# An adaLN layer's kernel: gate convolution on TensorE, tap read stepped, feed-forward transposes by DMA

## What was changed

In the attention part, the gate half of the convolution moves to TensorE: GpSimd builds four diagonal 128x128 fp32 matrices per group from the taps, and four fp32 matmuls of 512 columns, one per tap at shifted offsets, write the convolved gate over psZg; ScalarE then takes the SiLU straight from PSUM. The gate's tap pass on ScalarE and its three passes on VectorE are gone. The remaining fourth tap of the values now reads PSUM with a step of two and writes in order. The gate's input projection is issued in the middle of the tail's work. In the feed-forward part, the transposes on TensorE and their evictions on ScalarE are replaced by two transposing DMAs per unit, of 128x1024 and 128x4096 two-byte elements, issued by SyncE; VectorE subtracts the 1536 beforehand, in passes of its own.

```diff
--- before.py
+++ after.py
@@ -305,7 +305,7 @@
...
-            cg_sb = [sb(f"cg{i}", (128, T), F32, SA) for i in range(2)]
+            dg_sb = [sb(f"dg{i}", (128, 4 * 128), F32, SA) for i in range(2)]
...
@@ -471,12 +473,25 @@
                 e.wait_ge(a_zg, G + 1)
                 if G >= 2:
                     e.wait_ge(v_cv, G - 1)
+                    e.wait_ge(p_gc, G - 1)
                 for zb, k in ((zv_sb[G % 2], oc), (zg_sb[G % 2], 8 + oc)):
                     e.tensor_copy(out=zb[:, 0:3], in_=halo[:, 3 * k:3 * k + 3])
                 e.drain()
                 for zb, k in ((zv_sb[G % 2], oc), (zg_sb[G % 2], 8 + oc)):
                     e.tensor_copy(out=halo[:, 3 * k:3 * k + 3], in_=zb[:, T:T + 3])
                 e.drain().then_inc(g_hal, 1)
+
+            def ag_diag(e, G):
+                oc = G % 8
+                if G >= 2:
+                    e.wait_ge(p_gc, G - 1)
+                for d in range(4):
+                    i = e.tensor_scalar(out=dg_sb[G % 2][:, d * 128:(d + 1) * 128],
+                                        in0=ident[:],
+                                        scalar1=wcv_sb[:, (8 + oc) * 4 + d:
+                                                       (8 + oc) * 4 + d + 1],
+                                        scalar2=None, op0=ALU.mult)
+                i.then_inc(g_dg, 1)
...
@@ -491,6 +506,7 @@
                 e.wait_ge(pre_v, 1)
                 for g in range(-3, NG):
                     if g + 3 < NG:
+                        ag_diag(e, g + 3)
                         ag_halo(e, g + 3)
                     if g >= 0:
                         ag_carry(e, g)
@@ -585,10 +601,6 @@
                         out=two(cv_sb[b][:]), in0=dei(zv_sb[b][:, d:d + T]),
                         scalar=wcv_sb[:, oc * 4 + d:oc * 4 + d + 1],
                         in1=two(cv_sb[b][:]), op0=ALU.mult, op1=ALU.add)
-                    e.scalar_tensor_tensor(
-                        out=two(cg_sb[b][:]), in0=dei(zg_sb[b][:, d:d + T]),
-                        scalar=wcv_sb[:, (8 + oc) * 4 + d:(8 + oc) * 4 + d + 1],
-                        in1=two(cg_sb[b][:]), op0=ALU.mult, op1=ALU.add)
...
@@ -731,17 +743,20 @@
                     e.wait_ge(v_poly, G - 1)
                     e.wait_ge(v_cv, G - 1)
                 e.copy(out=zv_sb[b][:, 3:3 + T], in_=psZv[:])
-                e.activation(out=cv_sb[b][:].rearrange("p (r j) -> p j r", r=2),
-                             in_=psZv[:].rearrange("p (j r) -> p j r", r=2),
+                e.activation(out=two(cv_sb[b][:]), in_=dei(psZv[:]),
                              func=AF.Identity, scale=wcv_sb[:, oc * 4 + 3:oc * 4 + 4],
                              bias=col(cbv_sb, oc)).then_inc(a_zv, 1)
                 e.wait_ge(p_zg, G + 1)
-                e.copy(out=zg_sb[b][:, 3:3 + T], in_=psZg[:])
-                e.activation(out=cg_sb[b][:].rearrange("p (r j) -> p j r", r=2),
-                             in_=psZg[:].rearrange("p (j r) -> p j r", r=2),
-                             func=AF.Identity,
-                             scale=wcv_sb[:, (8 + oc) * 4 + 3:(8 + oc) * 4 + 4],
-                             bias=col(cbv_sb, 8 + oc)).then_inc(a_zg, 1)
+                if G >= 2:
+                    e.wait_ge(p_gc, G - 1)
+                e.copy(out=zg_sb[b][:, 3:3 + T], in_=psZg[:]).then_inc(a_zg, 1)
+
+            def aa_gate(e, G):
+                e.wait_ge(p_gc, G + 1)
+                if G >= NGATE:
+                    e.wait_ge(p_op, 8 * ((G - NGATE) // 8 + 1))
+                e.activation(out=two(gate[G % NGATE][:]), in_=dei(psZg[:]), func=AF.Silu,
+                             bias=col(cbv_sb, 8 + G % 8)).then_inc(a_gate, 1)
...
@@ -769,10 +784,6 @@
                 e.drain()
                 e.activation(out=tb[:], in_=phi[b][:], func=AF.Copy, bias=MAGIC) \
                     .then_inc(a_t, 1)
-                if G >= NGATE:
-                    e.wait_ge(p_op, 8 * ((G - NGATE) // 8 + 1))
-                e.activation(out=gate[G % NGATE][:], in_=cg_sb[b][:], func=AF.Silu) \
-                    .then_inc(a_gate, 1)
...
@@ -819,6 +830,7 @@
                     if 0 <= g + 1 < NG:
                         aa_sincos(e, g + 1)
                     if 0 <= g + 2 < NG:
+                        aa_gate(e, g + 2)
                         aa_phi(e, g + 2)
...
@@ -870,12 +882,25 @@
                     i = e.matmul(psZv[:], win_bf[fc][:, oc * 128:(oc + 1) * 128],
                                  h_bf[fc][:], start=(fc == 0), stop=(fc == 7))
                 i.then_inc(p_zv, 1)
+
+            def ap_zg(e, G):
+                oc = G % 8
+                if oc == 0:
+                    e.wait_ge(a_hf, 4 * (G // 8 + 1))
                 if G:
-                    e.wait_ge(a_zg, G)
+                    e.wait_ge(a_gate, G)
                 for fc in range(8):
                     i = e.matmul(psZg[:], win_bf[fc][:, D + oc * 128:D + (oc + 1) * 128],
                                  h_bf[fc][:], start=(fc == 0), stop=(fc == 7))
                 i.then_inc(p_zg, 1)
+
+            def ap_gc(e, G):
+                e.wait_ge(g_hal, G + 1)
+                e.wait_ge(g_dg, G + 1)
+                for d in range(4):
+                    i = e.matmul(psZg[:], dg_sb[G % 2][:, d * 128:(d + 1) * 128],
+                                 zg_sb[G % 2][:, d:d + T], start=(d == 0), stop=(d == 3))
+                i.then_inc(p_gc, 1)
...
@@ -947,18 +972,24 @@
                     if 0 <= g - 1 < NG:
                         ap_w(e, g - 1)
                     if 0 <= g + 2 < NG:
+                        ap_gc(e, g + 2)
                         ap_rp(e, g + 2)
                     if oc == 5 and t + 1 < NT:
                         ap_t(e, t + 1)
                         ap_zs(e, t + 1)
                     if g + 3 < NG:
                         ap_z(e, g + 3)
-                    if tail and oc in (1, 2):
-                        for j in range(4 * (oc - 1), 4 * oc):
+                    for half_ in range(2):
+                        if tail and oc in (1, 2):
+                            j = 4 * (oc - 1) + 2 * half_
                             ap_sr(e, t - 1, j)
-                    if tail and oc in (3, 4):
-                        for q in range(4 * (oc - 3), 4 * (oc - 2)):
+                            ap_sr(e, t - 1, j + 1)
+                        if tail and oc in (3, 4):
+                            q = 4 * (oc - 3) + 2 * half_
                             ap_o(e, t - 1, q)
+                            ap_o(e, t - 1, q + 1)
+                        if half_ == 0 and g + 3 < NG:
+                            ap_zg(e, g + 3)
...
@@ -969,8 +1000,7 @@
             xs = x_sb
             NXS = len(xs)
             psO = SB.enter_context(nc.psum_tensor("psO", [128, 1024], F32))
-            psTT = [SB.enter_context(nc.psum_tensor(f"psTT{i}", [128, 1024], F16))
-                    for i in range(2)]
+            psIa = SB.enter_context(nc.psum_tensor("psIa", [128, 128], BF16))
...
@@ -1149,13 +1178,35 @@
                 e.dma_start(out=out_d[u * 128:(u + 1) * 128, :],
                             in_=xs[u % NXS][:]).then_inc(d_out[u % NXS], 16)
 
+            def b_t1(e, u):
+                e.wait_ge(v_q1, u + 1)
+                if u:
+                    e.wait_ge(p_h, 4 * u)
+                    e.wait_ge(d_t2, 16 * (u - 1))
+                e.dma_start_transpose(out=q1f[:].rearrange("p (c r) -> p c r", c=8),
+                                      in_=q1h[:].bitcast(BF16)).then_inc(d_t1, 16)
+
+            def b_t2(e, u):
+                e.wait_ge(v_q2, u + 1)
+                if u:
+                    e.wait_ge(p_o, u)
+                e.wait_ge(d_t1, 16 * min(u + 2, NU))
+                e.dma_start_transpose(out=q2f[:].rearrange("p (c r) -> p c r", c=32),
+                                      in_=q2h[:].bitcast(BF16)).then_inc(d_t2, 16)
+
             def b_sync(e):
...
-                for u in range(NU):
-                    b_store(e, u)
-                    if u + NXS < NU:
-                        b_load(e, u + NXS)
+                b_t1(e, 0)
+                for i in range(NU + 1):
+                    if i + 1 < NU:
+                        b_t1(e, i + 1)
+                    if i:
+                        b_store(e, i - 1)
+                    if i < NU:
+                        b_t2(e, i)
+                    if i and i - 1 + NXS < NU:
+                        b_load(e, i - 1 + NXS)
...
@@ -1216,9 +1267,12 @@
                 e.drain()
                 quant_scale(e, c, 6, 7, 8)
                 if u:
-                    e.wait_ge(p_t1, u)
+                    e.wait_ge(d_t1, 16 * u)
                 e.tensor_scalar(out=q1h[:], in0=hln[:], scalar1=col(c, 8),
                                 scalar2=1536.0, op0=ALU.mult, op1=ALU.add)
+                e.drain()
+                e.tensor_scalar(out=q1h[:].bitcast(BF16), in0=q1h[:], scalar1=-1536.0,
+                                scalar2=None, op0=ALU.add)
```

(91 more changed lines are left out.)

## The program it belongs to

```python
h = layernorm(x) * (1 + ca) + sa
# attention part: per channel a causal convolution of 4 taps over time
z = h @ in_proj_w                          # 1024 -> 2080 = values, gate, 32 scores
z = conv(z, conv_w, 4 taps) + conv_b
x_val, x_gate = z[..., :D], silu(z[..., D:2*D])
p_w = exp(clip(score_scale * z[..., -K:])) * time_weight
phi = x_val * theta                        # 4 angles per channel
re, im = cumsum(p_w * poly * cos(phi)), cumsum(p_w * poly * sin(phi))   # over time
re, im = re / den, im / den                # den = cumsum(p_w)
y = rmsnorm(re, im) @ (W_re, W_im)         # block diagonal over 32 heads
x = x + ga * ((y * x_gate) @ out_proj_w)
# feed-forward part: rows quantized to 8 bits, ternary weights
h = layernorm(x) * (1 + cb) + sb
h = gelu(quant(rmsnorm(h)) @ wq(w1).T + b1)    # 1024 -> 4096
x = x + gb * (quant(rmsnorm(h)) @ wq(w2).T + b2)
```

## Baseline

| what | value |
|---|---|
| time, median of 3 runs | 3161.47 us (3158.08 to 3167.83) |
| the profiled execution's own time, and its span | 3161.71 us, 3160.2 us |
| the cores' spans | 3129.2 to 3160.2 us |
| busy over the span: PE, DVE, ACT, POOL | 69%, 67%, 62%, 5% |
| 500 to 1800 us (attention): PE, DVE, ACT busy of 1300 us; granted clock | 781.05, 1038.84, 1060.24; 0.73 |
| in that stretch: GpSimd instructions, at 6 in a group | 306, so 51 groups, 25.5 us each |
| 2500 to 3100 us (feed-forward): PE, DVE, ACT busy of 600 us; granted clock | 600.00, 360.58, 276.78; 1.00 |
| one tap on DVE (L584), one sine pass on ACT (L752) | 751 ns, 1906 ns |

### Its profile

One profiled execution on the slowest core, in us unless ns is written; L12 is line 12 of the kernel. 1 busy time (PEld: TensorE's weight loads), 2 busy tenths in 40 slices (PEclk: granted clock), 3 DMA queues, 4 the chain that ended last, 5 costly groups with the idle time before them and its releaser, 6 DMA issues.

```text
span 3160.2 us, 32417 instructions; the slowest of 8 cores (3129.2 to 3160.2 us)
## 1 busy us (share of the span) xinstructions
PE 2178.9 (69%) x9546; PEld 919.5 (29%) x9546; DVE 2120.9 (67%) x3081; ACT 1945.6 (62%) x1998; POOL 158.3 (5%) x410
## 2 busy tenths in 40 slices
PE   5745565665575666655666430159999999999999
PEld 0212222222232222222222210024444444444444
DVE  0248778877787777887787737686566565665663
ACT  0179887887888879878796514624544444445443
POOL 0001000010100100101011000000000000000000
PEclk8866677777686677777777665579999999999999
DMA  9600102002011020010100057201001000010000
GB/s 259 205 29 1 35 1 74 8 8 74 0 46 35 0 81 1 27 55 0 54 1 27 27 176 247 99 1 41 27 28 41 27 34 34 28 38 30 28 34 21
DMA packets 46171, 156.46 MB, mean 50 GB/s; under 512 B 5992, under 2 KB 6137, under 8 KB 41902
## 3 DMA queue, kind: packets, MB, share of 16 engines
q1 hardware_dynamic: 43054, 144.03, 13.7%
q0 software_dynamic: 2944, 10.36, 1.4%
HBM read 125.33 MB, written 33.57 MB: 50 GB/s over the span
## 4 chain that ended last, share of the span: by engine, by line
PE 45%; DVE 18%; ACT 13%; DVEq 7%; DMA 7%; issue 5%; ACTq 3%; SPq 2%; POOL 0%; POOLq 0%
PE psO L1400 14%; PE psH L1368 14%; DVE So L622 6%; DMA xmid<-xr 3%; DVEq L592 3%; PE psQ L907 3%; PE psH L1371 2%; DVE SC L611 2%; PE psTT L1386 2%; DVE cv L584 2%; PE psZv L870 2%; PE psR L283 2%; DVE psm L617 2%; DMA wst<-w1T 1%; ACT cg L740 1%
## 5 line engine op out<-in xcount | busy, mean ns | idle before, releaser
L1368 PE MATMUL psH<-w1q,q1f 128*128 128x512 bf16 x2048 | 489.7, 382 | 1.1 <-ACT iar L1304 1.1
L1400 PE MATMUL psO<-w2q,q2f 128*128 128x512 bf16 x2048 | 452.5, 379 | 0.0
L1312 ACT ACTIVATE h_act<-psH,cB 128x1024 bf16<-128x1024 f32 x128 | 142.8, 1116 | 394.0 <-PE psH L1371 393.7
L907 PE MATMUL psQ<-sq,gs_sb 128*32 128x512 bf16 x512 | 199.6, 560 | 221.2 <-ACT sq L787 221.2
L622 DVE TENSOR_TENSOR_SCAN So<-mask,psm 128x2063 bf16<-128x2063 bf16 x64 | 285.3, 4458 | 9.3 <-issue 0.5
L1400 PEld LDWEIGHTS psO<-w2q,q2f 128*128 128x128 bf16 x2048 | 196.6, 98 | 229.1
L898 PE MATMUL psYa<-SC,bd_sb 128*128 128x256 bf16 x512 | 87.6, 329 | 237.4 <-DVE SC L626 237.4
L1368 PEld LDWEIGHTS psH<-w1q,q1f 128*128 128x128 bf16 x2048 | 186.4, 98 | 222.8 <-issue 36.6
L749 ACT ACTIVATE tb<-phi 128x2048 f32<-128x2048 f32 x64 | 121.9, 1905 | 112.8 <-DVE phi L576 112.6
L870 PE MATMUL psZv<-hbf,win 128*128 128x512 bf16 x512 | 173.4, 500 | 14.9 <-ACT cs L724 12.7
L584 DVE SCALAR_TENSOR_TENSOR cv<-zv,wcv_sb,cv 128x512 f32<-128x512 f32 x192 | 144.1, 751 | 56.7 <-POOLq L479 47.2
(11 more groups left out here) (191 smaller groups left out, 3807.2 us busy)
## 6 DMA issues: line engine op xcount, KB each, us to landing
wmh<-wmod SPq DMA_DIRECT2D x16, 1536.0 KB, 25.3
x_sb<-x SPq DMA_DIRECT2D x32, 512.0 KB, 6.2
xr<-x SPq DMA_DIRECT2D x64, 256.0 KB, 2.9
xmid<-xr SPq DMA_DIRECT2D x64, 256.0 KB, 3.2
wst<-w1T SPq DMA_DIRECT2D x16, 1024.0 KB, 5.4
wst<-w2T SPq DMA_DIRECT2D x16, 1024.0 KB, 6.0
x_sb<-xmid SPq DMA_DIRECT2D x32, 512.0 KB, 3.2
out<-x_sb SPq DMA_DIRECT2D x32, 512.0 KB, 2.7
```

The lines of the kernel that those rows point to most:

```text
L907: i = e.matmul(psQ[0:K, :], gs_sb[:, oc * K:(oc + 1) * K], sq[:, k * T:(k + 1) * T], start=(oc == 0 and k == 0), stop=(oc == 7 and k == 7))
L1312: e.activation(out=h_act[:, p * D:(p + 1) * D], in_=psY[:, (p % 2) * D:(p % 2) * D + D], func=AF.Gelu, scale=col(cB[u % 4], 13))
L1368: e.matmul(ph, q1f[:, fc * 128:(fc + 1) * 128], w1q[:, fc * FF + n0:fc * FF + n0 + 512], start=(fc == 0), stop=False)
L1400: i = e.matmul(ph, q2f[:, fc * 128:(fc + 1) * 128], w2q[:, fc * D + nn * 512:fc * D + (nn + 1) * 512], start=(fc == 0), stop=(fc == 31))
```

## A guess before measuring

TensorE was taken to set the feed-forward pace, with ScalarE stalling behind TensorE's added matmuls in the attention stage. 3161 - 74 (transposes) - 40 (attention) = 3047 us, said as 3055, range 2940 to 3220.

## Timing with the edit

Change in run time: -3.7%.

| | before | after |
|---|---|---|
| time, median | 3164.51 us (4 runs) | 3046.49 us (4 runs, 3045.48 to 3053.88) |
| ratio, 95% interval | | 0.9634 (0.9611 to 0.9658) |
| last residual add of the attention part starts (`xr`) | 1858.0 us | 1803.4 us |
| first matmul into psH | 2040.8 us | 1986.7 us |
| span of the profiled execution | 3160.2 us | 3045.4 us |

Of the 114.8 us between the two traces, 54.6 lie ahead of the end of the attention part and 60.7 behind the first matmul into psH; the weight stage between them is the same.

The account below looks back on a forecast made before the run.

Parts of the forecast that it names:

- The transposes: Feed-forward stage, TensorE setting the pace: each group of eight transposes costs 0.46 us; five groups in 32 units, 74 us off.
- The length of the transposing DMA: Feed-forward stage: the 1 MB transposing DMA takes up to 12 us, an estimate, and must fit in some 15 us.
- The way to a slower kernel that it named: 1 MB transpose takes 22 us, unit about 39 us, attention stage 1 us per group slower: 3405 us; slower 0.25.
- The attention part: ScalarE and VectorE lose taps, TensorE gains four fp32 matmuls; net 0.6 us saved per group, 40 us in 64.
- The clock: Attention stage: psQ runs slow after 4.66 us of idling; a busier TensorE should hold the full clock more often; no separate size.
- The stepped tap read: Attention stage: ScalarE loses about half of the values' tap, besides the gate's tap of 1.27 us.
- the stall: Attention stage: ScalarE waits 0.3 to 4.5 us per group for the four matmuls, giving back some or all of its 1.9.

## Afterwards

### Why the prediction came out, and which of its terms did not

The forecast was 3055 us within 2940 to 3220; the kernel went from 3164.5 to 3046.49 us. The main cause of the 118 us is the removal of TensorE's transposes from the feed-forward part, 60.7 us by the two traces; with that part alone the kernel took 3114.5 us. The other half comes from the attention part, and there mostly from two things to which the forecast gave little or no room: a tap read with a step, and a later place in TensorE's order for the gate's projection.

*The transposes.* The forecast took 0.46 us for each group of eight, 74 us in all. The unit fell from 33.50 to 31.27 us, as it said. The step that missed is that the transposing DMA would be covered in every unit: in the last there is no next first matmul, TensorE waited 9.48 us for it and then began at the half clock, and 8.0 us went back. Besides, 31 distances of 2.23 us were saved where 32 of 2.30 were forecast. The term measured 60.7 us.

*The length of the transposing DMA.* The forecast took up to 12 us for 1 MB, against 15 of room; it landed in 7.4 us (1 MB), and in 3.1 us (256 KB), where a plain copy of 1 MB took 6.1. The way to a slower kernel that it named, a transpose of 22 us, was far off. The Trainium skill, "Advanced Engine Details and Errata", under X-Bar Transpose (TRN2), says that such DMAs are as fast as regular ones. Here the 1 MB one took a fifth longer than the plain copy of 1 MB, issue included.

*The attention part.* Forecast 40 us, found 54.6 by the traces, but not by the way forecast. The forecast had ScalarE and VectorE relieved by moving the gate's convolution to TensorE, ScalarE stalled for the four new matmuls between 0.3 and 4.5 us a group, and TensorE's clock held up by them. Measured: ScalarE's wait for the convolved gate came to 12 us in the whole stage, because the four took 3.7 us in about half of the groups and at most 4.9, near the full-clock end of the forecast, under 3.9 us of sine passes. The cost came elsewhere, in the steps where the tail of the tile before shares TensorE: VectorE waits for a product that stands behind them in TensorE's order. With the four matmuls cut to 4 columns the kernel took 3016.9 us and that wait fell from 111.9 to 81.9 us, so they cost 30 us. The work they replace was worth 38: the kernel with the gate's convolution back on ScalarE and VectorE took 3054.5 us, and 3054.5 - 3016.9 = 38. The net, 8 us, cannot be told from nothing: the two ratios to the kernel before, 0.9634 (0.9611 to 0.9658) and 0.9649 (0.9597 to 0.9700), overlap.

*The clock.* It did rise, from 0.73 to 0.84 between 500 and 1600 us, but the matmuls that raised it cost more than it gave. With the gate's convolution put back the clock was 0.75 and the time 3054.5 us; with four fp32 matmuls whose result nothing reads added to that, it was 0.82 and the time 3104.4. With the change's own four cut to 4 columns the clock fell to 0.76 and the time to 3016.9.

*What the forecast gave little or no room.* The stepped tap read was entered as "about half" of one pass, some 0.6 us of the 1.9 that the stall was to eat up in part or whole. It shortened the pass from 1.26 to 0.78 us by reading PSUM with a step of two and writing in order, in place of reading in order and writing alternately to two halves of the row. Undoing that alone cost 27 to 31 us (two runs), nearly all of the 0.48 x 64 = 31 us, which suggests that ScalarE is close to binding there. Both taps stepped with the feed-forward part, the gate's convolution and its place left as they were, gave 3078.7 us, 25 us below the 3103 that the feed-forward part gives by the traces and 36 below the 3114.5 measured with it alone. The new place of the gate's projection, behind the first two matmuls of the tail, was not in the forecast at all; it took 24 us more off (3078.7 to 3054.5), and with it VectorE's wait for the tail's products fell from 64.2 to 40.2 us. A pass of the same size with the same two pointer operands that is in order at both ends, from SBUF to SBUF, takes 0.80 us in the trace of the changed kernel, so it is the alternating write that was dear:

```profile
L782 ACT ACTIVATE pol<-cv,w x64: 797/802/807, 205.3 to 1712.3; 128x512 f32<-128x512 f32 x64
```

The Trainium skill, "ScalarE: Activation LUTs", under What ACT_TABLE_LOAD costs, gives 186 ns + 0.833 ns an element and 93 ns for each pointer operand, 799 ns as an estimate for this pass. The stepped pass, at 782 ns, and the one in order, at 802, agree with it.

So the total was near by luck, because the misses offset each other: 13 us too much for the transposes, 15 us too little for the attention part, and within that part a gate move that netted 8 us where it was to bring most of the 40, beside a stepped read and a new order of issue that brought the rest. By these figures the 118 us are 61 for the transposes, 25 for the stepped reads, 24 for the order and 8 for the gate's move. Left open is how the parts add to better than 10 us, as the runs were made on more than one chip: the feed-forward part alone measured 50 to 52 us where its own stage shows 60.7. In its traced execution the slowest core ran at a clock of 0.69 in the attention part, while core 5, at 0.74, had a span 56.6 us below that of the kernel before; that accounts for one run of four.

### What to carry to other kernels

Before work is moved to another engine, look at how the old engine's passes write: here a write that alternated between two places, turned into a read with a step, took 0.48 us off a pass of 1.26 us and moved nothing. An engine with idle time is still no free place for work if another engine waits, in order, for what stands behind it; look at the steps in which two stages share it, not at the mean. When a transfer is hidden behind the next iteration's work, count one iteration in which there is none.

### What the runs showed of the hardware

- ScalarE, 128x512 fp32 from PSUM to SBUF with pointers for scale and bias: 1.26 us when it read in order and wrote alternately to two halves of the row, 0.78 us when it read with a step of two and wrote in order.
- An fp32 matmul of 512 columns and 128 rows with a full 128x128 weight took 0.91 us in a run of four at the full clock (3.63 us from start to the next operation's start), against 0.22 us for a bf16 one in psO (7.01 us for 32).
- GpSimd took 1.26 us to scale a 128x128 matrix; its 319 us in all did not lengthen VectorE's tap on the values (751 ns before and after).
- The clock came back at different distances behind an idle stretch in one and the same kernel. Before the change psRp, 3.4 to 3.5 us behind the start of psQ, took 1.16 us in one step (2.4 GHz) and 2.07 us in the next (1.2 GHz), though psQ had begun after much the same idle time:

```profile
779.57 3.47 PE L907 MATMUL psQ<-sq,gs_sb 128*32 128x512 bf16 x8 [3.98 <-ACT sq L787]
782.97 1.16 PE L886 MATMUL psRp<-pw_sb,sel_sb 32*128 32x512 f32 x2
...
801.73 3.57 PE L907 MATMUL psQ<-sq,gs_sb 128*32 128x512 bf16 x8 [3.70 <-ACT sq L787]
805.23 2.07 PE L886 MATMUL psRp<-pw_sb,sel_sb 32*128 32x512 f32 x2
```
